# A new timetable for the projections of a cross-attention, self-attention and expert block on one core

**Profiler page.** The page is one execution under the profiler, slowest core; times in us unless marked ns, Lnnn a source line. Parts: engine busy times, 40 slices in busy tenths (PEclk is TensorE's granted clock), DMA queues, the critical chain, the costliest instruction groups (busy, mean ns, idle before and its releaser), DMA issues. The chain is left out here.

```text
span 561.6 us, 8313 instructions
## 1 busy us (share of the span) xinstructions
PE 471.6 (84%) x2535; PEld 276.1 (49%) x2535; DVE 390.6 (70%) x871; ACT 243.5 (43%) x483; POOL 207.6 (37%) x273
## 2 busy tenths in 40 slices
PE   3986999997999999999998699871399998988970
PEld 2633533344334345334332243231299888888960
DVE  4544579787678997779889779649856555554651
ACT  1012005655353654345556446592056554543620
POOL 4162103311004413403404429531555555555551
PEclk9978589998898997999999888796589999998985
DMA  8517550653184552363764860020211111211120
GB/s 226 148 63 218 165 82 4 226 180 86 39 131 100 190 207 58 89 122 59 193 204 135 163 142 2 2 77 1 71 33 56 56 60 45 61 45 52 60 53 14
DMA packets 40126, 54.99 MB, mean 98 GB/s; under 512 B 12685, under 2 KB 24475, under 8 KB 40092
## 3 DMA queue, kind: packets, MB, share of 16 engines
q1 hardware_dynamic: 34272, 38.37, 27.3%
q0 software_dynamic: 5328, 15.74, 8.8%
q10 hardware_dynamic: 492, 0.47, 0.3%
HBM read 36.73 MB, written 17.83 MB: 97 GB/s over the span
## 5 line engine op out<-in xcount | busy, mean ns | idle before, releaser
L741 DVE TENSOR_REDUCE mx<-amax 128x1 f32<-128x512 f32 x256 | 166.4, 678 | 44.7 <-PE amax L888 44.6
L593 ACT ACTIVATE probs<-sc 128x512 f32<-128x512 f32 x232 | 128.3, 596 | 156.2 <-PE sc L900 153.2
L888 PE MATMUL amax<-KS,QS 48*128 48x512 f32 x256 | 105.6, 495 | 11.1 <-DVE mx L741 6.1
L900 PE MATMUL sc<-QS,KS 50*128 50x512 f32 x232 | 92.5, 470 | 11.1 <-ACT probs L593 8.1
L900 PEld LDWEIGHTS sc<-QS,KS 50*128 50x128 f32 x232 | 37.2, 192 | 100.4 <-ACT probs L593 49.3
L888 PEld LDWEIGHTS amax<-KS,QS 48*128 48x128 f32 x256 | 42.0, 196 | 31.6 <-DVE mx L741 18.6
L1256 PE MATMUL amax<-W_hi,hid_hi 128*128 128x256 f32 x160 | 48.2, 301 | 4.3 <-DVE hid_lo L1156 4.0
L1256 PE MATMUL amax<-W_lo,hid_hi 128*128 128x256 f32 x160 | 46.7, 292 | 0.0
L1256 PE MATMUL amax<-W_hi,hid_lo 128*128 128x256 f32 x160 | 46.6, 291 | 0.0
L531 POOL TENSOR_TENSOR an<-av,rec 128x256 f32<-128x256 f32 x16 | 10.2, 638 | 91.1 <-DVE rec L730 91.0
L429 POOL TENSOR_SCALAR var_eps<-mv 128x4 f32<-128x4 f32 x12 | 2.8, 235 | 103.1 <-DVE mv L624 103.1
(11 more groups left out here) (223 smaller groups left out, 908.1 us busy)
## 6 DMA issues: line engine op xcount, KB each, us to landing
qk_dram<-HL SPq DMA_DIRECT2D x16, 512.0 KB, 4.0
QS<-qk_dram SPq DMA_DIRECT2D x90, 64.0 KB, 3.2
KS<-qk_dram SPq DMA_DIRECT2D x90, 64.0 KB, 3.1
W_sb<-in_L_ffn_W SPq DMA_DIRECT2D x8, 512.0 KB, 4.8
xc<-in_x SPq DMA_DIRECT2D x4, 512.0 KB, 3.6
xc<-in_ctx SPq DMA_DIRECT2D x4, 512.0 KB, 4.6
x_dram<-xc POOLq DMA_DIRECT2D x4, 512.0 KB, 3.5
res_dram<-t_a POOLq DMA_DIRECT2D x4, 512.0 KB, 3.9
```

Of the source, the lines that this page charges most:

```text
L593: nc.scalar.activation(probs[:, n % 8, c * 512:(c + 1) * 512], score_bank(u)[:, :], ACT.Exp, scale=SCALE).then_inc(exp_done, 1)
L741: nc.vector.reduce_max(mx[:, to:to + 1], amax[m % 3][:, :], AX.X).then_inc(max_done, 1)
L888: nc.tensor.matmul(amax[m % 3][:, :], QS[rows, pair, chunk * P:(chunk + 1) * P], KS[rows, pair, :], start=True, stop=True).then_inc(A_full, 1)
L900: nc.tensor.matmul(score_bank(u)[:, :], KS[rows, pair, kc * P:(kc + 1) * P], QS[rows, pair, :], start=True, stop=True).then_inc(sc_full, 1)
```

**Timings so far.**

- time, median of 3 runs: 569.15 us (567.54 to 573.48)
- the profiled execution, its own time: 563.75 us
- its span: 561.6 us
- TensorE (PE) busy: 471.6 us, 84%
- VectorE (DVE) busy: 390.6 us, 70%
- ScalarE (ACT) busy: 243.5 us, 43%
- GpSimd (POOL) busy: 207.6 us, 37%
- mean granted TensorE clock: 0.900
- largest group of instructions: row maxima, L741, 256 of 678 ns, 166.4 us

**Reference program.**

```python
# x, ctx: (4, 512, 256); shortened
qh = split(layernorm(x) @ wq + bq) * gqw;  gq = sum_tokens(qh)
kh = split(ctx @ wk + bk) * gq * gkw;      gk = sum_tokens(kh)
x = x + tanh(g_xattn) * (merge(split(ctx @ wv + bv) * gk + qh) @ wo + bo)
src = layernorm(x)
q, k, v = (src @ W + b for W, b in ((Wq, bq), (Wk, bk), (Wv, bv)))
attn = softmax(q k^T / 4) v @ Wo + bo                    # 16 heads
y = layernorm(src + attn) * ln1_g + ln1_b
e = floor(y @ router_w + router_b) mod 4
z = relu(y @ W1[e] + b1[e]) @ W2[e] + b2[e]
out = x + tanh(g_ffn) * (layernorm(y + z) * ln2_g + ln2_b)
```

**Patch.** The projections of the next batch are placed 4 to 9 half-steps earlier, but those of v move from before their batch into its first half-steps (from -36 to -2), for batch 0 too, whose v leaves `LEAD`. The maxima are taken 28 half-steps ahead rather than 24. The output projection O moves from half-step 72 to 87, with its residual, layer norm and dot products; for batch 2 these keep about their old place (`LAST_OUT`), and for batch 3 they follow the timetable as before. On the sync queue the stores and loads of the stacks come 3 to 6 half-steps earlier (one 5 later), the maxima's transfers 4 earlier, the loads of the experts' weights at new half-steps, and the load of batch 1's tokens stands ahead of one wait and six transfers. TensorE waits for v a half at a time. Five matmuls whose result nobody reads, into the idle bank `pv`, stand before batch 1's first transpose of normalised tokens, where TensorE waits for VectorE. No other arithmetic is changed.

```diff
--- before.py
+++ after.py
@@ -221,47 +221,55 @@
 
 
         UNITS = 16 * G
-        AHEAD = 24
+        AHEAD = 28
         PV_AFTER = 5
         WIDE, PV_AFTER_WIDE = 208, 7
 
-        BLOCKS = {-92: ("cT", 0, 0), -90: ("cT", 1, 0), -89: ("xT", 0, 0), -88: ("xT", 1, 0), -82: ("gv", 0, 0),
-                  -81: ("V", 0, 0), -80: ("V", 0, 1), -78: ("Q", 0, 0), -77: ("Q", 0, 1), -76: ("V", 1, 0), -74: ("V", 1, 1), -73: ("Q", 1, 0), -72: ("Q", 1, 1),
-                  -68: ("Y", 0, 0), -66: ("Y", 0, 1), -65: ("Y", 1, 0), -64: ("Y", 1, 1), -50: ("sT", 0, 0), -49: ("sT", 1, 0),
-                  -46: ("q", 0, 0), -45: ("q", 0, 1), -44: ("q", 1, 0), -42: ("q", 1, 1), -41: ("k", 0, 0), -40: ("k", 0, 1), -38: ("k", 1, 0), -37: ("k", 1, 1),
-                  -36: ("v", 0, 0), -34: ("v", 0, 1), -33: ("v", 1, 0), -32: ("v", 1, 1), 72: ("O", 0, 0), 74: ("O", 0, 1), 75: ("O", 1, 0), 76: ("O", 1, 1)}
-        EVICT = {-91: ("cT", 0), -89: ("cT", 1), -88: ("xT", 0), -87: ("xT", 1), -49: ("sT", 0), -48: ("sT", 1),
-                 -44: ("q", 0), -41: ("q", 1), -39: ("k", 0), -36: ("k", 1)}
-        VECTOR = {-103: (("x", 0),), -101: (("x", 1),), -100: (("x", 2),), -98: (("x", 3), ("x", TT)),
-                  -93: (("scale", 0),), -92: (("scale", 1),), -91: (("scale", 2), ("scale", 3)), -88: (("cT", 0),), -86: (("cT", 1),), -81: (("gv", 0),),
-                  -79: (("V", 0),), -76: (("Q", 0),), -73: (("V", 1),), -71: (("Q", 1),), -65: (("Y", 0),), -64: (("x1", 0),), -62: (("x1", 1),),
-                  -63: (("Y", 1),), -61: (("x1", 2),), -60: (("x1", 3), ("x1", TT)), -56: (("src", 0), ("src", 1)), -54: (("src", 2), ("src", 3)),
-                  -43: (("q", 0),), -40: (("q", 1),), -38: (("k", 0),), -35: (("k", 1),), -33: (("v", 0),), -31: (("v", 1),),
-                  75: (("O", 0),), 76: (("r", 0),), 77: (("O", 1),), 78: (("r", 1),), 79: (("r", 2),), 80: (("r", 3), ("r", TT)),
-                  81: (("dot", 0),), 83: (("dot", 1),), 86: (("dot", 2),), 96: (("dot", 3),), 111: (("xn", 0), ("xn", 1)), 113: (("xn", 2), ("xn", 3))}
-        VECTOR.update({16 * g + 18 + i: ((part, g),) for g in range(G) for i, part in ((0, "av"), (1, "rec")) + (((4, "aT"),) if g % 2 else ())})
-        QUEUE = {-117: ("load", 0), -42: ("store", 0), -39: ("store", 1), -37: ("store", 2), -36: ("stack", (0, "q")), -34: ("store", 3),
-                 -31: ("stack", (0, "k")), -22: ("stack", (1,)), -6: ("stack", (2,)), 2: ("stack", (3,))}
-        QUEUE.update({16 * g - 8: ("maxima", g) for g in range(G)})
-        GPSIMD = {-98: "ln0", -90: "bias", -59: "ln1", -53: "x1", -47: "residual", 80: "ln2", 113: "xf"}
+        BLOCKS = {-98: ("cT", 0, 0), -96: ("cT", 1, 0), -95: ("xT", 0, 0), -93: ("xT", 1, 0), -92: ("V", 0, 0), -90: ("V", 0, 1), -88: ("gv", 0, 0),
+                  -86: ("Q", 0, 0), -84: ("Q", 0, 1), -82: ("V", 1, 0), -81: ("V", 1, 1), -79: ("Q", 1, 0), -78: ("Q", 1, 1),
+                  -74: ("Y", 0, 0), -72: ("Y", 0, 1), -70: ("Y", 1, 0), -68: ("Y", 1, 1), -56: ("sT", 0, 0), -55: ("sT", 1, 0),
+                  -52: ("q", 0, 0), -51: ("q", 0, 1), -50: ("q", 1, 0), -48: ("q", 1, 1), -47: ("k", 0, 0), -46: ("k", 0, 1), -44: ("k", 1, 0), -43: ("k", 1, 1),
+                  -2: ("v", 0, 0), 0: ("v", 0, 1), 3: ("v", 1, 0), 5: ("v", 1, 1)}
+        EVICT = {-97: ("cT", 0), -95: ("cT", 1), -94: ("xT", 0), -92: ("xT", 1), -55: ("sT", 0), -54: ("sT", 1),
+                 -50: ("q", 0), -47: ("q", 1), -45: ("k", 0), -42: ("k", 1)}
+        VECTOR = {-109: (("x", 0),), -107: (("x", 1),), -106: (("x", 2),), -104: (("x", 3), ("x", TT)),
+                  -99: (("scale", 0),), -98: (("scale", 1),), -97: (("scale", 2), ("scale", 3)), -94: (("cT", 0),), -92: (("cT", 1),), -87: (("gv", 0),),
+                  -86: (("V", 0),), -83: (("Q", 0),), -79: (("V", 1),), -76: (("Q", 1),), -71: (("Y", 0),), -70: (("x1", 0),), -69: (("x1", 1),),
+                  -67: (("Y", 1),), -66: (("x1", 2),), -65: (("x1", 3), ("x1", TT)), -61: (("src", 0), ("src", 1)), -60: (("src", 2), ("src", 3)),
+                  -49: (("q", 0),), -46: (("q", 1),), -44: (("k", 0),), -41: (("k", 1),), 1: (("v", 0),), 6: (("v", 1),)}
+        for g in range(G):
+            VECTOR.update({16 * g + 18 + i: ((part, g),) for i, part in ((0, "av"), (1, "rec")) + (((4, "aT"),) if g % 2 else ())})
+        QUEUE = {-116: ("load", 0), -48: ("store", 0), -45: ("store", 1), -43: ("store", 2), -42: ("stack", (0, "q")), -40: ("store", 3),
+                 -37: ("stack", (0, "k")), -26: ("stack", (1,)), -9: ("stack", (2,)), 7: ("stack", (3,))}
+        QUEUE.update({16 * g - 12: ("maxima", g) for g in range(G)})
+        GPSIMD = {-104: "ln0", -96: "bias", -64: "ln1", -58: "x1", -52: "residual"}
         GPSIMD.update({16 * g + 20: ("an", g) for g in range(G)})
-        FIRST_LAYERS = {14 + 14 * i: i for i in range(E * KD)}
+        OUT_BLOCKS = {87: ("O", 0, 0), 89: ("O", 0, 1), 91: ("O", 1, 0), 92: ("O", 1, 1)}
+        OUT_VECTOR = {90: (("O", 0),), 91: (("r", 0),), 92: (("r", 1),), 94: (("O", 1),), 95: (("r", 2),), 96: (("r", 3), ("r", TT)),
+                      102: (("dot", 0),), 104: (("dot", 1),), 105: (("dot", 2),), 107: (("dot", 3),), 109: (("xn", 0), ("xn", 1)), 111: (("xn", 2), ("xn", 3))}
+        OUT_GPSIMD = {96: "ln2", 111: "xf"}
+        LAST_OUT = 15
+        FIRST_LAYERS = {u: i for i, u in enumerate((14, 48, 63, 78, 112, 127, 203, 207))}
         EARLY = [(w, part) for w in (0, 1, 3) for part in range(2)]
         SPLITS = {202 + 4 * i: i for i in range(2 * 3)}
-        SECOND_LAYERS = {144 + 10 * i: i for i in range(2 * E)}
+        SECOND_LAYERS = {u: i for i, u in enumerate((174, 177, 189, 191, 211, 215, 219, 223))}
 
         BEGIN = -54
         END = B * UNITS
         OVER = 7
 
         LEAD = [("cT", 0), ("cT", 1), ("V", 0), ("xT", 0), ("xT", 1), ("V", 1), ("gv", 0), ("Q", 0), ("Q", 1), ("Y", 0), ("Y", 1),
-                ("sT", 0), ("sT", 1), ("q", 0), ("q", 1), ("k", 0), ("k", 1), ("v", 0), ("v", 1)]
+                ("sT", 0), ("sT", 1), ("q", 0), ("q", 1), ("k", 0), ("k", 1)]
         LEAD_BANK = {"cT": (0, 1), "V": (4, 5), "xT": (2, 3), "gv": (6,), "Q": (7, 0), "Y": (1, 2),
-                     "sT": (3, 4), "q": (5, 6), "k": (7, 2), "v": (0, 1)}
+                     "sT": (3, 4), "q": (5, 6), "k": (7, 2)}
 
         def at(table, u):
 
-            return [(b, table[u - b * UNITS]) for b in range(B) if u - b * UNITS in table and (b > 0 or u >= -8)]
+            return [(b, table[u - b * UNITS]) for b in range(B) if u - b * UNITS in table and (b > 0 or u >= -12)]
+
+        def out_at(table, u):
+
+            return [(b, table[u + LAST_OUT * (b == B - 2) - b * UNITS]) for b in range(B - 1) if u + LAST_OUT * (b == B - 2) - b * UNITS in table]
 
         def bank_of(task, i, b):
 
@@ -368,9 +376,9 @@
             sp.wait_ge(lo_done, 1)
             sp.wait_ge(stack_ready, 1)
             load_parts("q", 0, 0)
+            load_tokens(1)
             sp.wait_ge(lo_done, 2)
             load_parts("q", 1, 0)
-            load_tokens(1)
             for r in range(2):
                 for c in range(2):
                     sp.wait_ge(lo_done, 3 + c)
@@ -531,7 +539,7 @@
                 nc.gpsimd.tensor_tensor(an[:, :, g % 2, :], av_v[:, :, 0:DH], rec[:, :].unsqueeze(2).broadcast_to([P, S // 32, DH]), ALU.mult).then_inc(an_done, 1)
 
             for u in range(BEGIN, END + OVER):
-                for b, what in at(GPSIMD, u):
+                for b, what in at(GPSIMD, u) + out_at(OUT_GPSIMD, u):
                     if what[0] == "an":
                         normalised(b, what[1])
                     if what == "ln0":
@@ -641,7 +649,7 @@
                     dve.wait_ge(cT_done, b * 2 + i + 1)
                     if b == 0:
                         dve.wait_ge(consts_ready, EARLY_CONSTS)
-                    wait(dve, dot_done, (b - 2) * (TT + 2))
+                    wait(dve, dot_done, (b - 3) * (TT + 2))
                     wait(dve, csum_done, b * 2 + i)
                     nc.vector.tensor_tensor_reduce(out=t1[:, :], in0=cT[:, i, :], in1=gkw_row[:, :], scale=1.0, scalar=0.0,
                                                    op0=ALU.mult, op1=ALU.add, accum_out=csum[:, i:i + 1]).then_inc(csum_done, 1)
@@ -675,6 +683,7 @@
                         dve.wait_ge(x1_done, b * 2 + i // 2 + 1)
                     if i == 0:
                         dve.wait_ge(mv_done[0], b * TT + TT)
+                        wait(dve, mv_done[2], (b - 2) * TT)
                     stats_of(b, 1, xin, i)
                 elif task == "src":
                     if i == 0:
@@ -700,12 +709,13 @@
                     if i in (0, 2):
                         dve.wait_ge(r_done, b * 2 + i // 2 + 1)
                     if i == 0:
-                        dve.wait_ge(mv_done[1], min(b + 2, B) * TT)
+                        dve.wait_ge(mv_done[0], min(b + 4, B) * TT)
+                        dve.wait_ge(mv_done[1], min(b + 3, B) * TT)
                     stats_of(b, 2, t_r, i)
```

(13 more changed lines are left out.)

**Forecast.** TensorE, at its granted clock, was taken to bound the attention part. Waits -5 us, the start -2 and v's work +1 gave about -6 us: 563 us, range 555 to 570 us.

**Effect.** Run time went up by 0.87%.

The changed kernel is slower: 575.11 us median of 26 runs against 568.93 us for the kernel before, ratio 1.0087 with a 95% interval of 1.0045 to 1.0129. Single executions of either kernel scatter by 15 to 20 us, and the ratio goes by those within 1.5% of the fastest of their kernel. The forecast was 563 us, faster, with a range of 555 to 570 us.

The account below looks back on a forecast made before the run.

Parts of the forecast that it names:

- only waits and the clock can bring time: Attention part, 60 to 365 us: TensorE has few waits and the change removes almost no work, so no other gain is possible.
- the sum: Whole kernel: -5 us for waits, -2 for the start, +1 for v work, about -6 us, giving 563 us.
- 5 us won of 7.4 us of waits for transfers: TensorE's waits of 4.4 and 3.0 us: both covered by earlier requests, 5 us counted because something else partly ends the wait.
- the stacks are requested two half-steps earlier against the maxima that read them: Stacks' parts of q and k: requested about two half-steps earlier, at some 1.1 us a half-step, helping cover the transfer waits.
- 1 us for batch 0's v: After the first score: batch 0's v matmuls, 3.62 us, leave the lead but come back inside the timetable, costing 1 us.
- the first score would come only about 1 us earlier: Start: the maxima's transfer, issued at 78.26 us behind 36 unmoved stack loads, limits the gain to about 1 us.
- 2 us from the clock through the dummies: Start: five dummy matmuls in 5.25 us of idle time may keep the clock up; 2 of some 5 us counted.
- the other side: Group boundaries and side banks: crowding costs each batch 2 us, clock drops more often, 574 us; slower by over 1%: 0.11.

**Why the prediction was wrong.**

The main cause that the runs show for the slower time is the output work of the last batch but one. The change moved its last two steps, normalising on VectorE and scaling with a 512 KB store and a 512 KB load on GpSimd, 17 half-steps earlier. The large store now leaves at the moment when the last group's row maxima pass through DRAM. That small transfer then took 7.8 us where it had taken 4.9 us; TensorE waited 3.3 us for it where it had waited 0.9 us, and ran at 1.2 GHz for 6 us more. Half-steps 208 to 255 took 42.3 and 43.4 us in two traces, 36.8 and 36.7 us in the kernel before. With only those two steps back they took 36.3 us, with all of that batch's output work on VectorE and GpSimd back 37.1 us.

Two things stay open. In the whole time the gain is not shown: the ratio to the kernel before was 1.0038 (0.9987 to 1.0089) with all of that work back, which overlaps the 1.0087 of the changed kernel, and 1.0126 (1.0015 to 1.0237), from few runs, with only the two steps back. And the moved steps lie behind half-step 224, but half of the late loss lies ahead of it. Half-steps 208 to 224, with the same matmuls, took 18.1 and 18.3 us, before 14.9 and 15.0; TensorE had about 10 and 12 us at 1.2 GHz there, before about 3. No run brought this back: 16.9 us with the two steps back, 20.6 us with all of that work back. Not tested as causes are the dot products on VectorE, placed closer together, two of which took 1.07 to 1.70 us where all four had taken 0.40 to 0.67, and the loads of the experts' weights, more of which now fall into this stretch (DMA share 0.39, before 0.10). Behind half-step 224 the change by itself shortened the stretch, as four maxima's matmuls had left it: 21.9 us before, 19.4 us with the two steps back, and 25.1 us with them moved. So the two steps cost some 5.7 us there.

Point by point:

- The prediction said that TensorE bounds the attention part and that only waits and the clock can bring time. Right, but it looked for waits that the change would take away, and for new ones only in the side banks and at the group boundaries. The output work of batch 2 (the last but one of the batches 0 to 3) was taken, without a look at each step, to keep about its old place; its projection does, and the last steps behind it do not. This is the step that failed: the sum has no term for that work, and the stretch where it lies measured +6.6 us (43.4 less 36.8), 2.4 us of them the longer wait for the last maxima.
- It counted 5 us won of 7.4 us of waits for transfers. In half-steps 16 to 208 these waits were 6.5 and 6.9 us in the two traces before, and 0.6 to 5.8 us, 2.9 on the mean, in six with the changed timetable: some 4 us won, so the size was about right, but not in every execution. The wait for the maxima's transfer, 0.85 us at the last group before, was 3.3 us there after. That the stacks are requested two half-steps earlier against the maxima that read them is true of the first group of heads only; for the second the distance stays 14 half-steps, for the third it falls from 14 to 13, for the fourth from 22 to 13. It is the third group of the last batch that TensorE still waited for, 0.8 to 3.5 us, in four of the six.
- It counted 1 us for batch 0's v, moved out of the lead. The lines that answer it, timeline of the changed kernel, second trace, where half-steps 0 to 16 run from 85.75 to 104.67 us:

```profile
86.42 1.13 PE L844 MATMUL side<-w_second,srcT 128*128 128x256 f32 x4
...
101.89 1.13 PE L836 MATMUL side<-srcT,w_second 128*128 128x512 f32 x2
```

  Of v's four groups of matmuls, 1.13 us each, three lie behind the first score: 3.4 us. In the lead this work cost nothing, since TensorE had 5.25 us idle there for want of the next batch's tokens; with v put back there the first score came at 82.9 us, with v moved at 84.0 and 85.8. Moving it put free work on the busiest engine, and the dummies then filled the hole that it left. The term was undersized by some 2.4 us; no run tested it alone at full clock. Half-steps 0 to 16 took 4.7 us longer (18.9 against 14.2 us, both at full clock), but not all of that is loss: three groups of batch 1's q, another 3.4 us, moved in from the middle, where they had begun at 102.06 us, behind half-step 16, and one group of 1.1 us moved out.
- It said that the first score would come only about 1 us earlier, because the queue's stack loads hold the maxima's transfer. The first score came at 84.0 and 85.8 us, before at 85.2 and 86.6 us: right. But that the queue is what holds it is true in one trace only (a wait of 4.42 us). With the transfer sent ahead of the last stack no wait was left, and the score came at 87.3 us, as TensorE's own work ended no sooner.
- It counted 2 us from the clock through the dummies. Without them the first score came at 84.3 us, so no gain is to be seen there, and in one of the two traces with them TensorE ran at 1.2 GHz from 53 to 70 us all the same.
- For the other side it named the crowding of the side banks and the group boundaries, at 2 us a batch, and 574 us. That this is near the 575.1 us measured is luck: next to nothing of it shows in the changed kernel. But the crowding is real: with v put back at its old half-steps beside the moved output projection, TensorE waited 4.9 us for v's evictions and the kernel took 588.8 us, ratio 1.040.

The balance, of the changed kernel's trace nearest to its median against the mean of the two traces before: start -0.2, half-steps 0 to 16 +4.7, the middle -6.8, half-steps 208 to 255 +6.7, the rest -1.1, in all +3.3 us. The middle's 6.8 us are q's 3.4 us, which went to half-steps 0 to 16, 4.6 us of waits and a clock of 0.97 against 0.94 and 0.93; these come to more than 6.8, and what took the rest back was not found. In five other traces with the same timetable there it ran at 0.89 to 0.94 and took 234 to 243 us, so this gain is not steady: half-step 208 was reached at 333.1 and 337.5 us before, and between 333.1 and 347.8 us in these six. Only the late loss is there in every trace with the two steps moved. The medians lie 5 to 6 us apart.

For the loss at 1.2 GHz behind a wait, the Trainium skill, "TensorE: Matmul & The Clock Gate", section "HAM oscillation — how this bites in real kernels", says that a wait for a transfer lets the clock fall and the work behind it start slow. The trace agrees: after the 3.3 us wait the pairs of score matmuls took 0.79 us, and 0.51 us only from 373.8 us. The longer stretch at 1.2 GHz ahead of it, 339.7 to 360.2 us, does not fit so well: TensorE's longest wait near its start was 1.35 us, and with the last two steps back a wait of 1.33 us at the same place was followed by 3.4 us at 1.2 GHz.

**What to carry to other kernels.**

When a timetable is moved, follow every piece of it to its new neighbours, above all large transfers on another queue: a small transfer that TensorE waits for must not meet them. Work that stands in a hole of the bounding engine is free; taking it out cost nearly its full length here, 3.4 of 3.6 us. Where the clock makes single executions differ by 10 us, compare stretches between the same instructions in two traces of each kernel, before a cause is named from one, and count first what work has moved across a stretch's ends.

**What the hardware showed.**

The small store of the maxima (16 KB) took 3.38 us until the loads behind it were issued when a 512 KB store was under way, and 1.96 and 1.98 us when none was; the loads then took 4.42 us to the score beside a 512 KB load, against 2.89 us or less. The Trainium skill, "DMA: Bandwidth & Descriptors", section "Latency and other measured facts", says that access to device memory takes longer under load and that the fixed cost of a transfer falls with less load; these numbers agree.

TensorE stayed at 1.2 GHz while it was busy nearly without a break. Windows of the changed kernel, first trace:

```profile
296.00:310.00 14.00, 12.91 (x52) 3.97 (x56) 12.24 (x34) 6.20 (x12) 2.40 (x4) 0.50 0.37 60
310.00:326.70 16.70, 15.92 (x61) 4.61 (x61) 10.45 (x20) 7.59 (x15) 6.22 (x9) 0.50 0.81 199
```

28.8 of 30.7 us busy, all at half clock, and in the second trace 9.40 of 9.40 us from 342.0 to 351.4 us. In that time it did only score matmuls of 48 or 50 rows and those with 32 columns of weights. The timeline of the first trace where the clock rose:

```profile
326.59 1.17 PE L844 MATMUL side<-w_second,srcT 128*128 128x256 f32 x4
327.69 0.50 PE L910 MATMUL sc<-QS,KS 50*128 50x512 f32 x1
```

It rose as the first 128x128 matmuls of v came. But such matmuls alone do not bring it up: in the second trace, from 53 to 70 us, TensorE was busy all the time at 1.2 GHz with 128x128 matmuls among its work.

```profile
53.00:70.00 17.00, 17.00 (x38) 7.75 (x38) 9.08 (x18) 0.00 (x0) 0.00 (x0) 0.50 0.61 194
```

What holds the clock down in such stretches stays open.

Also seen, not tested: a dot product on VectorE took 0.45 us at one place, and 1.37 us where a step of GpSimd's splitting of weights lasted from before its start to nearly its end. Timeline with the last two steps back:

```profile
355.70 0.45 DVE L731 CUSTOM_DVE_ANT_0 t<-t_r,rows_bc 128x256 f32<-128x256 f32 x1
...
360.76 2.42 POOL L528 TENSOR_TENSOR W_lo<-xcT,W_hi 128x1024 fp32r<-128x1024 f32 x1
...
362.09 1.37 DVE L731 CUSTOM_DVE_ANT_0 t<-t_r,rows_bc 128x256 f32<-128x256 f32 x1
```
